# Cross attention with the values of its four key-value heads projected and copied once

## The edit

For items 8 to 15 the value projection streams 32 columns of weights in place of 128, the copy to `vbd3` moves four heads in place of sixteen, and the weighted-value matmul of query head `head` reads the block of its key-value head, `head // 4`. The weight pack B is 96 columns narrower. Items 0 to 7 and the rest of the kernel stay.

```diff
+KV = 4
...
-    "B": [("B_wq", D), ("B_wk", D), ("B_wv", D), ("B_bq", 1), ("B_bk", 1), ("B_bv", 1), ("B_wo", D), ("B_bo", D)],
+    "B": [("B_wq", D), ("B_wk", D), ("B_wv", KV * DH), ("B_bq", 1), ("B_bk", 1), ("B_bv", 1), ("B_wo", D), ("B_bo", D)],
...
-            p = weights_of(k)
+            p, width = weights_of(k), (KV if second(k) else H) * DH
             for n in range(2):
-                last = nc.tensor.matmul(psV[:, n * D:(n + 1) * D], tokens_of(k)[:, n * P:(n + 1) * P], w(p + "_wv"),
+                last = nc.tensor.matmul(psV[:, n * D:n * D + width], tokens_of(k)[:, n * P:(n + 1) * P], w(p + "_wv"),
                                         start=True, stop=True)
...
-                                                vbd3[:, k % 3, n, head, :, :].rearrange("p e v -> p (e v)"), start=True, stop=True)
+                                                vbd3[:, k % 3, n, head // (H // KV) if second(k) else head, :, :].rearrange("p e v -> p (e v)"),
+                                                start=True, stop=True)
...
-                nc.scalar.activation(vbd3[r, k % 3, :, :, e, 0:DH], psV[r, 0:2 * D].rearrange("p (t h d) -> p t h d", t=2, d=DH),
+                n = KV if second(k) else H
+                nc.scalar.activation(vbd3[r, k % 3, :, 0:n, e, 0:DH], psV[r, 0:2 * D].rearrange("p (t h d) -> p t h d", t=2, d=DH)[:, :, 0:n, :],
                                      ACT.Copy).then_inc(t.v.sem, 1)
...
-        "B_wv": grouped(i["L0_xattn_w_v"]).T,
+        "B_wv": np.asarray(i["L0_xattn_w_v"]).T,
```

More of the change, by code:

```diff
@@ L2272, in layouts @@
     c.update({
-        "B_wq": np.asarray(i["L0_xattn_w_q"]).T, "B_wk": grouped(i["L0_xattn_w_k"]).T, "B_wv": grouped(i["L0_xattn_w_v"]).T,
+        "B_wq": np.asarray(i["L0_xattn_w_q"]).T, "B_wk": grouped(i["L0_xattn_w_k"]).T, "B_wv": np.asarray(i["L0_xattn_w_v"]).T,
         "B_bq": col(i["L0_xattn_b_q"]), "B_bk": col(grouped(i["L0_xattn_b_k"])), "B_bv": col(grouped(i["L0_xattn_b_v"])),
```

## The computation

```python
Q = query @ w_q.T + b_q                       # 128 columns
K = key @ w_k.T + b_k                         # 32 columns
V = value @ w_v.T + b_v                       # 32 columns
Q = Q.reshape(B, S, NUM_KV_HEADS, GROUP, D_K).transpose(0, 2, 3, 1, 4)
K = K.reshape(B, S, NUM_KV_HEADS, D_K).transpose(0, 2, 1, 3)
V = V.reshape(B, S, NUM_KV_HEADS, D_K).transpose(0, 2, 1, 3)
scores = einsum('bhgsd,bhtd->bhgst', Q, K) * scale
out = einsum('bhgst,bhtd->bhgsd', softmax(scores), V)
return out.transpose(0, 3, 1, 2, 4).reshape(B, S, D_MODEL) @ w_o.T + b_o
```

## Baseline

| | before |
|---|---|
| median of the runs, us | 227.88 |
| profiled execution, us | 228.81 |
| span of the profile's slowest core (core 1), us | 227.0 |
| spans of the other cores, us | 224.1 to 225.5 |
| granted clock, core 1 / core 0 | 0.992 / 1.000 |
| PE busy | 212.5 us (94%) |
| DVE busy | 149.8 us (66%) |
| ACT busy | 132.5 us (58%) |
| POOL busy | 121.3 us (53%) |
| share of PE in the chain that ended last | 64% |

### Profiler output for the unedited kernel

One profiled execution on the slowest core, in us unless ns is written; L12 is line 12 of the kernel. 1 busy time (PEld: TensorE's weight loads), 2 busy tenths in 40 slices (PEclk: granted clock), 3 DMA queues, 4 the chain that ended last, 5 costly groups with the idle time before them and its releaser, 6 DMA issues.

```text
span 227.0 us, 8347 instructions; the slowest of 8 cores (224.1 to 227.0 us)
## 1 busy us (share of the span) xinstructions
PE 212.5 (94%) x3495; PEld 152.2 (67%) x3495; DVE 149.8 (66%) x415; ACT 132.5 (58%) x259; POOL 121.3 (53%) x169
## 2 busy tenths in 40 slices
PE   8799999999999999999999999979999898888895
PEld 5456667677677767687677757668677666656653
DVE  4254767788888788775866447794788138754633
ACT  2633568787666679776656527464467227672052
POOL 8378898888889888987543110341640056320100
PEclk9999999999999999999999889999999999999999
DMA  5543545434534000000000000000000000000000
GB/s 104 140 150 95 147 139 151 96 113 138 146 118 118 4 3 3 4 3 3 3 3 6 0 3 3 3 0 0 3 3 3 3 0 3 0 0 3 0 3 23
DMA packets 3349, 9.87 MB, mean 43 GB/s; under 512 B 368, under 2 KB 880, under 8 KB 3312
## 3 DMA queue, kind: packets, MB, share of 16 engines
q1 hardware_dynamic: 3312, 9.34, 14.7%
HBM read 9.21 MB, written 0.13 MB: 41 GB/s over the span
## 4 chain that ended last, share of the span: by engine, by line
PE 64%; DVE 15%; POOL 6%; ACT 6%; issue 4%; DMA 4%; SPq 0%; POOLq 0%; ACTq 0%; DVEq 0%
PE psO L1875 13%; PE psS L1811 9%; PE psT L1820 6%; PE psK L341 6%; PE psV L1798 3%; PE psS L341 3%; DMA x<-x_tiles 2%; PE psQ L341 2%; PE psK L334 2%; DMA w_A<-weights_A 2%; PE psV L1903 2%; PE psK L1772 2%; PE psO L448 2%; POOL kx L2068 1%; PE psT L341 1%
## 5 line engine op out<-in xcount | busy, mean ns | idle before, releaser
L1635 DVE TENSOR_REDUCE maxes<-psS 128x16 f32<-128x1024 f32 x32 | 39.0, 1219 | 16.6 <-PE psS L1811 16.5
L1811 PE MATMUL psS<-kx,qT 32*64 32x256 f32 x512 | 35.3, 388 | 0.2 <-DVE maxes L1635 0.2
L2068 POOL TENSOR_TENSOR kx<-kT,w_A 128x1024 f32<-128x1024 f32 x15 | 28.4, 1893 | 11.7 <-ACT kT L2000 11.6
L1820 PE MATMUL psT<-qx,kT 32*64 32x256 f32 x512 | 33.6, 375 | 0.0
L2079 POOL TENSOR_TENSOR qx<-qT,w_A 128x1024 f32<-128x1024 f32 x16 | 30.3, 1893 | 2.4 <-PE psT L1820 2.4
L2008 ACT ACTIVATE shifted<-psT 128x1024 f32<-128x1024 f32 x16 | 16.4, 1022 | 12.4 <-PE psT L1820 12.3
L1588 ACT ACTIVATE xn<-x,in_shift,in_rstd 128x128 f32<-128x128 f32 x32 | 14.0, 485 | 16.2 <-POOL in_shift L1581 12.7
L2008 ACT ACTIVATE probs<-psT 128x1024 f32<-128x1024 f32 x16 | 16.4, 1023 | 10.2 <-PE psT L1820 10.1
L1820 PEld LDWEIGHTS psT<-qx,kT 32*64 32x64 f32 x512 | 20.3, 131 | 2.7
L1811 PEld LDWEIGHTS psS<-kx,qT 32*64 32x64 f32 x512 | 16.2, 131 | 6.4 <-issue 3.2
L1875 PEld LDWEIGHTS psO<-vbd,probs 128*64 128x64 f32 x512 | 16.2, 138 | 5.5 <-issue 5.5
(11 more groups left out here) (355 smaller groups left out, 463.9 us busy)
## 6 DMA issues: line engine op xcount, KB each, us to landing
w_D<-weights_D SPq DMA_DIRECT2D x4, 477.5 KB, 3.8
w_F<-weights_F SPq DMA_DIRECT2D x3, 512.0 KB, 3.7
context<-ctx_T SPq DMA_DIRECT2D x2, 512.0 KB, 4.4
w_D<-weights_D SPq DMA_DIRECT2D x2, 477.0 KB, 4.2
w_C<-weights_C SPq DMA_DIRECT2D x2, 418.5 KB, 3.3
x<-x_tiles SPq DMA_DIRECT2D x1, 768.0 KB, 5.0
w_C<-weights_C SPq DMA_DIRECT2D x1, 419.0 KB, 3.6
w_A<-weights_A SPq DMA_DIRECT2D x1, 329.0 KB, 4.6
```

What stands on the lines that cost most here:

```text
L1635: nc.vector.tensor_reduce(maxes[:, k % 2, 2 * half:2 * half + 2, 0:2 * HG], psSS[:, :].rearrange("p (g r m) -> p g r m", g=2, m=S), AX.X, ...
L1811: last = nc.tensor.matmul(psS[g % 2][o:o + 64, (b // 2) * 256:(b // 2) * 256 + 256], qT4[rows_of(g), k % 4, batch(b)], kx2[rows_of(g), k % ...
L1820: last = nc.tensor.matmul(psT[g % 2][64 * e:64 * e + 64, n * 256:n * 256 + 256], kT4[rows_of(g), k % 4, batch(b)], qx2[rows_of(g), k % 2, ...
L2068: nc.gpsimd.tensor_tensor(kx2[:, k % 2, :, :], bc(kT4[:, k % 4, :], 1, HG), bc(w("headmask"), 2, TOK), ALU.mult).then_inc(t.kx.sem, 1)
```

## On the chip

The edit cost 4.1% of the run time.

| | before | after |
|---|---|---|
| median, us (lowest to highest of six runs after) | 227.95 | 238.06 (236.78 to 238.22) |
| ratio to before, 95% interval | | 1.0411 [1.037, 1.0453] |
| span of the slowest core of the profile, us | 227.0 (core 1) | 236.3 (core 6) |
| spans of the other cores, us | 224.1 to 225.5 | 224.6 to 235.1 |

A forecast was written before the change was run, and what follows sets the result against it. TensorE was taken to bound the cross-attention steps where the change acts. Six steps saving 0.2 us each, 1.2 us in all, with nothing from the last two steps or ScalarE's copies, gave 226.7 us, range 225.6 to 227.7.

The forecast's parts named there:

- TensorE bounds the cross-attention steps: Cross-attention chain of waits: one TensorE group follows the other, with 0.64 us of value projection before the transpose of the maxima.
- 0.2 us saved per projection: Value projection of cross attention: streaming 32 columns instead of 128 shortens the group from 0.64 to about 0.42 us a step.
- 64 stationary columns at 0.03 us a load, doubled: Shortest value-projection record: values matmuls load 64 columns in 0.03 us each, so twice the columns should need about 0.065 us.
- six steps gain, 1.2 us in all: Six of the eight steps projecting these values: the saving lies on the chain, 6 x 0.2 = 1.2 us.
- ScalarE's shorter copies nothing: ScalarE's two copies of the values shrink, but ScalarE mostly waits for TensorE in these steps; nothing counted.
- the last two steps gain nothing: Last two of the eight steps: the transpose of the maxima already waits for VectorE, so the shorter projection gains nothing.
- 0.24 us for both waits: Last two steps: the transpose of the maxima was said to wait 0.24 us for VectorE already.
- the granted clock as the way to end slower: Slowest core: one more clock dip, 1.2 us gained and 2.5 us lost, gives 229.2 us; slower by over 2%: chance 0.02.

## Afterwards

### Why the prediction was wrong

**The main cause.** The last value projections of the cross attention stream a quarter of the columns. Behind them, at 126 to 128 us, TensorE's granted clock falls to 0.50 (1.2 GHz), and on about half the cores it stays there for 24 or 27 us. With the last two projections narrow and the other six wide the kernel took 237.64 us; with the last two wide and the other six narrow it took 227.90 us, against about 228 us before and 238.06 us with the change. A core that stays low spans 235.0 us in the median, one that does not about 225 us.

**The step that failed.** The prediction put the narrow projections of the last two steps at nothing, because TensorE waits there anyway, and put the clock at one dip of 2.5 us with a chance of 2%. In time the two are worth nothing, as it said; what they did to the clock cost 10.0 to 11.7 us on every core whose clock stayed low, and 25 of 48 did.

**Expected: TensorE bounds the cross-attention steps.** Right for the six steps in which it saw a gain. The chain there was TensorE groups from end to end, and the shorter projection shortened it. The same fact makes the clock costly: in the 40 us from 116 to 156 us of the kernel before TensorE is busy 37.4 us. From the transpose of the maxima behind the last value projection to the first matmul of the next layer a core without a fall needs 21.4 us, one with 23.9 us at 0.50 needs 31.4 to 31.8 us, one with 27.3 us at 0.50 needs 33.0 or 33.1 us. So a long fall costs 10.0 to 11.7 us.

**Expected: 0.2 us saved per projection.** The mechanism was right, the size not. The term was carried over from matmuls with 64 stationary columns at 0.03 us a load, doubled. Four loads of 128x128 fp32 took 0.52 us before and 0.52 us after, 0.13 us each, and the group went from 0.64 to 0.56 us. Saved were 0.08 us: the projection was nearly bound by its loads already. The row that told it was in hand, and the estimate replaced it by a neighbour of another shape. The Trainium skill, "TensorE: Matmul & The Clock Gate", section "LDWEIGHTS (loading the stationary operand)", says that a load's time goes by its stationary columns; the unchanged 0.52 us agrees. In this kernel's rows the time is not in proportion to them, though: a single load took 0.19 us with 128 columns and 0.14 us with 64, and in a row they followed each other every 0.13 and every 0.03 us.

**Expected: six steps gain, 1.2 us in all, and ScalarE's shorter copies nothing.** From the transpose of the maxima behind item 7's value projection to the one behind item 13's, which are the six steps, TensorE needed 43.71 us before and 43.03 us after (medians of eight cores): 0.68 us saved. With the short copies in place and the stream wide it needed 43.38 us. So the narrow stream gave 0.35 us, less than 6 x 0.08, and the copies with what else came with the change 0.33 us, nearly all in one step (the one that ends with item 10's projection went from 7.00 to 6.65 us). How they shorten a step in which no wait of TensorE is recorded was not tried. Where the clock held, cores at 0.996 or more span 224.6 us in the median after and 225.2 to 225.4 us before, which fits.

**Expected: the last two steps gain nothing, since TensorE waits there.** In time that is right: the two steps take 14.8 us before and after, although the prediction used 0.24 us for both waits and the second is 0.40 us (0.6 us over the two before, 0.8 us after). But that stretch is where the clock is at the edge. In the kernel before, with all projections wide, core 1 had already fallen for a moment, from 128.9 to 132.3 us (windows: window, length, PE busy and records, granted clock, DMA share, GB/s):

```profile
124.00:128.00 4.00, 3.60 (x69) 1.00 0.00 0
128.00:132.00 4.00, 4.00 (x50) 0.61 0.01 4
```

**Expected: the granted clock as the way to end slower, 229.2 us at 2%.** The right mechanism with a wrong size and chance. It was priced by one short fall, 2.5 us between two cores, and taken to be the accident of one core. A fall of that length by itself cost 1.5 us (22.9 us in place of 21.4); the rest was scatter between cores. Short falls were common before (33 of 248 cores at a mean clock of 0.992 or 0.993), but the change brings the long kind, on 25 of 48 cores, and a median over the slowest of eight cores meets it in each execution.

**Is it the waiting or the streaming?** With four bf16 matmuls of 96 columns ahead of the narrow projections TensorE was busier from 116 to 128 us than in the kernel before and waited less for VectorE (0.5 us over the last two steps against 0.6), and 17 of 48 cores still stayed low (237.01 us). With two fp32 matmuls of ones over the missing 96 columns none of 80 did (227.16 us). And with all projections wide but the wait kept (3.77 of 4.00 us busy, as before) none of 80 did (227.56 us). So what is streamed decides here, not the busy time of the profile, and not the number of columns alone, which is the same in both fillers. The Trainium skill, "TensorE: Matmul & The Clock Gate", section "What's actually happening", says that a gate passes the full or half the clock by how busy TensorE has been, and watches on its own time base. The two levels agree with the rows (1.00 and 0.50), and so does the scatter among cores that run one program. Busy, however, cannot be read as the profile's busy time: on core 6 after the change the rows show TensorE busy for 27.1 of the 27.3 us at 0.50.

**Not the cause.** The four-head copy and the shared block of values: with both in place and the stream wide, 227.56 us. The earlier arrival at the tail: with six items narrow, 227.90 us.

**Open.** How long a fall lasts goes with where it begins (the table at the end), but what in the work behind it lifts the clock again was not tried. Nor was how much less streaming than in the kernel before would still hold, nor which difference between the bf16 and the fp32 filler counts: number format, passes, length, or the data, as every second value of the bf16 one is 0.

### What to carry to other kernels

Work cut from TensorE in a stretch where it already waits for another engine gains nothing and can cost the clock of the dense stretch that follows, so look at the granted clock of every core around such a stretch. Here it was held by real or idle fp32 matmuls of the old width ahead of it, and not by shorter bf16 ones, so a filler has to be tried before it is trusted. A core that dips in the kernel before is a warning that the stretch is at the edge; price the long fall (here 0.42 to 0.43 us for each us at 0.50), not the dip. When a matmul's moving side is cut, read the loads of that very group first: if they take nearly the group's time, the cut saves little.

### What the runs showed of the hardware beyond that

- Falls in this place come in four lengths, and the length goes with where the fall begins. The traces of one execution of each of the eight kernels hold 27 such falls. Starts are counted from the start of the transpose of the maxima behind the last value projection; the cost is what the way from there to the next layer's first matmul takes above 21.4 us.

| fall begins after, us | time at 0.50, us | cores | cost, us |
|---|---|---|---|
| 0.4 to 0.6 | 27.3 | 2 | 11.5 to 11.7 |
| 0.8 to 1.2 | 6.8 | 7 | 2.9 to 3.0 |
| 1.3 to 2.56 | 23.9 | 12 | 10.0 to 10.4 |
| 2.61 to 2.95 | 3.4 | 6 | 1.5 |

- In the four kernels whose last projection is narrow or narrow with the bf16 filler, 25 of 32 cores of these traces fall. In the four that stream its full width 2 of 32 do, both in the last row of the table (2.8 and 2.9 us). So what the narrow projection adds is falls that begin earlier, and these include all the long ones. The mean clocks of the four lengths are 0.942, 0.985, 0.949 and 0.992 or 0.993.
- A change of 96 streamed columns in two matmuls of one item, ahead of the fall, moved the long kind from 0 of 248 cores to 18 of 40.
- Four bf16 matmuls (128x128 stationary, 96 columns, 0.34 us in all, every second value 0) did not hold the clock; two fp32 matmuls with as many columns (four records, 0.69 us) did.
